# Two graph layers on one core: scatter loads issued by the sync engine, and the work between the layers done chunk by chunk

### What does this kernel compute?

```python
h = maximum(_layernorm(x), 0)                      # layer 0
norm = where(degs > 0, rsqrt(degs), 0)[:, None]    # degs: edges per destination
agg = _segment_sum((h * norm)[src] * edge_w[:, None], dst)
x = x + (agg * norm) @ weight.T + b
h = maximum(_layernorm(x), 0)                      # layer 1, edge_attr is (400000, 32)
msg = relu(h[src] + edge_attr @ We + be)
x = x + relu((h + _segment_sum(msg, dst)) @ W1 + b1) @ W2 + b2
```

### Which lines change?

The three loads of `ea_out` in each iteration are issued by SP, after the fifth row spread of the iteration, and no longer by ACT. ACT's last staging of scatter slots moves from inside the last rounds to behind them. Between the layers POOL adds the bias of one chunk and then clears the same columns of the upper half of `agg`, chunk after chunk, where it had waited for all matmuls and had cleared the half in one piece. PE turns the rows of a chunk three chunks behind its matmuls, in three PSUM banks of their own, where it had turned all of them after the last chunk, through four banks; ACT's copies of them stand inside the loop of deviations. ACT stages the indices of layer 1 ahead of that loop.

```diff
+        def ht_bank(n):
+            return ps[0:D, (4, 6, 7)[n % 3], :]
+        def turns_of(chunk):
+            return [n for n in range(HT_T) if chunk * CHC < (n + 1) * GROUP4 <= (chunk + 1) * CHC]
         def halves(n):
...
                              .partition_broadcast(P)).then_inc(b_lo_loaded[g % SLOTS], 16)
+            def load_scatter(b):
+                count = min(SPI, SSEC - SPI * b) if isinstance(b, int) else SPI
+                wait(sp, scattered, 16 * TILES * SPI * b)
+                sp.sem_inc(turn, 1)
+                for u in range(count):
+                    sp.dma_start(ea_out[:, u, :], ea_flat[SPI * b + u]).then_inc(ea_out_loaded, 16)
...
                         spread_rows(i - 1, g)
+                        if g == SLOTS:
+                            load_scatter(i - 1)
             sp.wait_ge(zeros_ready, 1)
...
-                    pool.wait_ge(mid_mm, NMG)
-                    nc.gpsimd.memset(agg[D:, :], 0.0).then_inc(half_zeroed, 1)
-                    pool.wait_ge(half_zeroed, 1)
+                    upper = agg[D:, 0:N].rearrange("f (p c) -> f p c", c=NC)
                     pool.wait_ge(ld_par, 16 * LOADS)
...
                         pool.wait_ge(own_ready, c + 1)
+                        wait(pool, half_zeroed, c)
                         nc.gpsimd.tensor_tensor(tbl3[:, cs, :], hbuf[:, cs, :],
...
                                                 ALU.add).then_inc(chunk_ready, 1)
+                        pool.wait_ge(chunk_ready, CH + c + 1)
+                        nc.gpsimd.memset(upper[:, :, cs], 0.0).then_inc(half_zeroed, 1)
+                    nc.gpsimd.memset(agg[D:, N:], 0.0).then_inc(half_zeroed, 1)
...
+                def keep_own(chunk):
+                    aggc = agg[0:D, 0:N].rearrange("f (p c) -> f c p", c=NC)
+                    for n in turns_of(chunk):
+                        act.wait_ge(ht_mm, n + 1)
+                        nc.scalar.copy(aggc[:, n * GROUP4:(n + 1) * GROUP4, :],
+                                       ht_bank(n)[:, 0:GROUP4 * NP].rearrange("f (c p) -> f c p", p=NP)).then_inc(ht_ev, 1)
                 def root(c):
...
                         root(c - 1)
+                    if L == 1 and c >= 4:
+                        keep_own(c - 4)
                 root(CH - 1)
+                if L == 1:
+                    for c in range(CH - 4, CH):
+                        keep_own(c)
             deviations(0)
...
                 nc.scalar.copy(stage_slot[:, 0:count * TILES], rel_f[:, bass.ds(n * TILES, count * TILES)]).then_inc(slot_staged, 1)
-                for u in range(count):
-                    act.dma_start(ea_out[:, u, :], ea_flat[n + u]).then_inc(ea_out_loaded, 16)
...
                         stage_next(i)
-                    if beat == 6 and within(i, 1, NB):
+                    if beat == 6 and within(i, 1, NB - 1):
                         stage_scatter(i + 1, late)
...
             first_rounds_in_parts(act, first_layer)
-            deviations(1)
+            stage_scatter(NB + 1, True)
             act.wait_ge(layer_done, 1)
...
                 stage_columns(s, SL * TPR + s * TILES)
-            aggc = agg[0:D, 0:N].rearrange("f (p c) -> f c p", c=NC)
-            for n in range(HT_T):
-                act.wait_ge(ht_mm, n + 1)
-                nc.scalar.copy(aggc[:, n * GROUP4:(n + 1) * GROUP4, :],
-                               ps[0:D, n % 4, 0:GROUP4 * NP].rearrange("f (c p) -> f c p", p=NP)).then_inc(ht_ev, 1)
+            deviations(1)
...
                     dve.wait_ge(own_ready, CH)
-                    dve.wait_ge(half_zeroed, 1)
+                    dve.wait_ge(half_zeroed, CH + 1)
                     link(mul(xres[:, :, :], xres[:, :, :], mean[:, :].unsqueeze(2).to_broadcast([NP, NC, D]), ALU.add))
...
                     pe.wait_ge(w0c_ready, 1)
+                    def turn_own(chunk):
+                        pe.wait_ge(own_ready, chunk + 1)
+                        for n in turns_of(chunk):
+                            if n >= 3:
+                                pe.wait_ge(ht_ev, n - 2)
+                            for c in range(GROUP4):
+                                last = nc.tensor.transpose(ht_bank(n)[:, c * NP:(c + 1) * NP], hbuf[:, n * GROUP4 + c, :],
+                                                           ident[0:NP, 0:NP])
+                            last.then_inc(ht_mm, 1)
                     for n in range(NMG):
...
                         last.then_inc(mid_mm, 1)
-                    pe.wait_ge(own_ready, CH)
-                    for n in range(HT_T):
-                        if n >= 4:
-                            pe.wait_ge(ht_ev, n - 3)
-                        for c in range(GROUP4):
-                            last = nc.tensor.transpose(ps[0:D, n % 4, c * NP:(c + 1) * NP], hbuf[:, n * GROUP4 + c, :],
-                                                       ident[0:NP, 0:NP])
-                        last.then_inc(ht_mm, 1)
+                        chunk = (n + 1) * MG // CHC - 1 - 3
+                        if (n + 1) * MG % CHC == 0 and chunk >= 0:
+                            turn_own(chunk)
+                    for chunk in range(CH - 3, CH):
+                        turn_own(chunk)
                     pe.wait_ge(ht_ev, HT_T)
...
```

### Where does the old version spend its time?

How to read it: one execution, slowest core, us unless ns; L and a number is a source line. 1 busy time by engine, 2 the same in 40 slices (tenths; PEclk the granted TensorE clock), 3 DMA queues, 4 the chain that set the end, 5 groups by cost and what they waited for, 6 DMA issues and landing times.

```text
span 5300.5 us, 201837 instructions
## 1 busy us (share of the span) xinstructions
PE 4312.6 (81%) x71174; PEld 3573.6 (67%) x71174; DVE 3673.2 (69%) x6083; ACT 3325.8 (63%) x13887; POOL 3803.4 (72%) x3727
## 2 busy tenths in 40 slices
PE   1277777777777777777777758999999999999999
PEld 1267777777677777676767656777777777777775
DVE  8788888888888888888888854444444444444443
ACT  5498988999899989888989832333333333333332
POOL 4277777777777777777777747777777777777774
PEclk8699898888899889989998969999999999999999
DMA  1343344444344433323323325444444444444443
GB/s 65 130 116 113 115 115 115 109 114 115 113 114 116 110 88 84 81 82 85 85 81 85 86 74 128 111 111 112 111 112 111 111 111 111 112 111 112 112 111 78
DMA packets 530594, 550.73 MB, mean 104 GB/s; under 512 B 121200, under 2 KB 492048, under 8 KB 529527
## 3 DMA queue, kind: packets, MB, share of 16 engines
q1 hardware_dynamic: 369093, 430.11, 27.8%
q0 software_dynamic: 116800, 94.44, 9.0%
q10 hardware_dynamic: 44640, 25.42, 1.8%
HBM read 457.36 MB, written 92.22 MB: 104 GB/s over the span
## 4 chain that ended last, share of the span: by engine, by line
PE 40%; ACT 24%; POOL 16%; issue 11%; DMA 3%; DVE 3%; ACTq 2%; SPq 0%; POOLq 0%; DVEq 0%
POOL slot_attributes L657 12%; ACT xres L786 12%; PE ps L1598 9%; PE ps L1609 7%; ACT ea L796 7%; PE ps L1591 5%; PE ps L1595 4%; ACT cells_more L786 3%; POOL g L620 3%; PE ps L1482 3%; PE ps L1491 2%; PE ps L1577 2%; PE ps L1484 2%; DMA slot_attributes<-g,stage_slot 2%; DVE ea L937 2%
## 5 line engine op out<-in xcount | busy, mean ns | idle before, releaser
L620 POOL DMA_INDIRECT g<-table,stage x2100 | 2080.0, 990 | 808.4 <-issue 565.3
L657 POOL DMA_INDIRECT slot_attributes<-g,stage_slot x1550 | 1620.0, 1045 | 493.3 <-issue 465.2
L786 ACT ACTIVATE xres<-xres,quad 128x98 f32<-128x98 bf16 x4160 | 1179.7, 447 | 0.1
L1533 PE MATMUL ps<-rows 128*64 128x64 f32 x20384 | 871.3, 239 | 193.4 <-DVE rows L1191 192.9
L796 ACT ACTIVATE ea<-ps,rows 128x64 f32<-128x64 f32 x4368 | 986.6, 369 | 38.1 <-PE ps L1533 36.1
L866 ACT ACTIVATE relw<-ps 128x448 f32<-128x448 f32 x434 | 237.1, 546 | 1219.3 <-PE ps L1598 1110.7
L1533 PEld LDWEIGHTS ps<-rows 128*64 128x64 f32 x20384 | 779.5, 151 | 246.4 <-DVE rows L1191 229.7
L1544 PE MATMUL ps<-rel_b,ea 128*64 128x112 f32 x8736 | 681.3, 284 | 262.5 <-ACT ea L796 259.8
L1544 PEld LDWEIGHTS ps<-rel_b,ea 128*64 128x64 f32 x8736 | 544.2, 149 | 323.5 <-ACT ea L796 313.2
L904 DVE TENSOR_TENSOR rel_b<-ps,rows 128x784 f32<-128x784 f32 x728 | 701.8, 964 | 31.9 <-PE ps L1544 30.8
L1598 PEld LDWEIGHTS ps<-rows 128*64 128x64 f32 x12152 | 425.7, 137 | 242.7 <-issue 222.2
(11 more groups left out here) (196 smaller groups left out, 6459.9 us busy)
## 6 DMA issues: line engine op xcount, KB each, us to landing
rows<-cell_rows SPq DMA_DIRECT2D x1162, 224.0 KB
slot_attributes<-g SPq DMA_DIRECT2D x62, 784.0 KB
relw<-slot_attributes SPq DMA_DIRECT2D x434, 112.0 KB
g<-table,stage POOLq DMA_INDIRECT x2100
ea<-in_edge_attr_dram SPq DMA_DIRECT2D x315, 80.0 KB
g<-in_edge_attr_dram ACTq DMA_DIRECT2D x310, 80.0 KB
slot_attributes<-g,stage_slot POOLq DMA_INDIRECT x1550
table<-rows SPq DMA_DIRECT2D x20, 312.5 KB
```

What stands on the lines that cost most here:

```text
L620: nc.gpsimd.indirect_dma_start(out=g[:, s, j, :], out_offset=None, in_=table_dram[L][:, :], in_offset=bass.IndirectOffsetOnAxis(ap=stage[: ...
L657: nc.gpsimd.indirect_dma_start(out=ea_dram[:, :], out_offset=bass.IndirectOffsetOnAxis(ap=stage_slot[:, c:c + 1], axis=0), in_=ea_out[:, u ...
L786: last = nc.scalar.mul(cells_kw[s % RING][:, j, v, :], cell_oh[:, k, :], kv_row[:, v, k:k + 1])
L1533: last = nc.tensor.matmul(found_p(g)[h * POS:(h + 1) * POS, n, :], lo_oh[:, HOT_AT[g], n, h, :], tab[:, h * HALF + g * GT + n, :], start=T ...
```

### What were the times without the change?

| | |
|---|---|
| median of 3 runs | 5307.8 us |
| profiled execution | 5302.82 us, span 5300.5 us |
| busy share of the span | PE 81%, DVE 69%, ACT 63%, POOL 72% |
| mean granted TensorE clock | 0.925 |
| layer 0, 200 to 1700 us | POOL busy 1125.19 us of 1500 |
| layer 0, 1700 to 2900 us | POOL busy 918.30 us of 1200 |
| chain that ended last | PE 40%, ACT 24%, POOL 16%, issue 11%, DMA 3%, DVE 3%, ACTq 2% |

### What was expected?

The prediction took POOL, nearly full, to bound layer 0, and PE's matmuls, clearing, bias, store and reload to form the path between the layers. Sum: 5308 - 40 - 10 = 5258 us; predicted 5260 us, 5225 to 5300.

### What happened to the run time?

Change in run time: -0.98%.

The changed kernel takes 5258.7 us (median of 4 runs, 5253.67 to 5261.46) against 5310.27 us for the kernel before beside it, 51.6 us less (a ratio of 0.9902, 95% interval 0.9885 to 0.992). The profiled execution has a span of 5251.9 us, 48.6 us less than before. Two later comparisons of the same two kernels gave 0.9911 (0.9897 to 0.9926) and 0.99 (0.9883 to 0.9916).

A forecast was written before the change was run, and what follows sets the result against it.

The forecast's parts named there:

- Main cause: Layer 0: moving the three loads to SP takes 1.35 us off ACT each iteration; POOL then limits, 40 us gained.
- the bound of layer 0: Layer 0: gain limited to what POOL waited for, 0.65 us an iteration, at most 68 us over 104 iterations.
- POOL's smaller waits: Layer 0: POOL's waits besides the 28.4 us for ACT's staging; with them about 44 us of 1900.
- The 40 us taken: Layer 0: gain counted as two thirds of the 68 us bound, 40 us.
- the late reload: Between the layers: the last SP load holds back the reload of xres, which sets DVE's start, by about 4 us.
- it is ACT's time that counts: Layer 0: with the loads on SP, the 1.35 us of issuing come off ACT in every iteration.
- The strongest way to a slower kernel: Layer 0: SP's load lands after POOL's gathers, POOL waits 1 us in each of 104 iterations, about 5350 us; slower: 0.07.
- the stretch between the layers: Between the layers: bias and clearing go under the matmuls, last bias ends near 3152 us instead of 3163, 10 us gained.
- 10.76 and 29.89 us off the tail: Between the layers: POOL's clearing, 10.76 us, and bias of nine chunks, from 29.89 us in all, go under PE's matmuls.
- 11 us of turns: Between the layers: turning rows costs about 1.7 us a chunk, so PE's stage grows by some 11 us.
- DVE's operations waiting behind POOL's: Between the layers: DVE's short operations will wait behind POOL's; no size given.
- a term put at nothing: After the last bias: store, reload and layer 1 stay as they were, no gain counted.

### Why was the prediction right?

The forecast was 5260 us, 5225 to 5300; measured were 5258.7 us. The sign, the engine that sets layer 0 and the size of the whole were right. That the sum came within 2 us is luck: in layer 0 and between the layers, terms that were too high and too low made up for each other.

**Main cause, right: ACT's issuing of the scatter loads made POOL wait, and POOL sets layer 0.** I had said that ACT loses 1.35 us an iteration to issuing the three loads, that POOL is nearly full, and that therefore only POOL's own waits can be won, 68 us at most and likely 40. With SP's loads alone the kernel took 5259.3 us against 5303.1 for the one before it and 5253.2 for the whole change in the same comparison: 44 of 50 us. (That kernel also has ACT's last staging behind its rounds, which was not run apart; it acts at the end of layer 0 only.) With the loads back on ACT and the rest of the change kept, POOL waited again, 27.8 us above its constant in two stretches of together 2100 us. In the profiles of the kernels before and after, one iteration from 500 to 1700 us goes from 27.32 to 26.77 us. Summed over POOL's rows, its waits above the constant 0.31 us between two indirect DMAs go from 13.5 us to none, 0.31 us an iteration at 44 iterations; and one indirect DMA goes from 1.045 to 1.034 us at the mean, times 20 in an iteration another 0.22 us. Together 0.53 of the 0.55 us. From 2000 to 2900 us the waits fall by 11.2 us in 33 iterations, 0.34 us, and the DMAs take 0.003 us more each: 0.28 us an iteration is what is left (27.40 to 27.12). The waits are the steady part, about 29 us in all from 500 to 3000 us; the DMAs' own time moves both ways, and why is open.

**Misread, and made up for: the bound of layer 0.** The forecast added POOL's smaller waits to the 28.4 us for ACT and got 44 us of 1900, 68 us in 104 iterations. Those smaller ones are at most 0.3 us each, the constant that stands before every indirect DMA, and could not be won. Above 0.31 us there were 23.7 us in that stretch, 0.34 us an iteration and 36 us in 104. The 40 us taken (two thirds of 68 would be 45), 36 after the late reload told below, are more than the waits could give. That 39.0 us were measured is in part luck: the waits above the constant gave about 29 us, and the shorter DMAs some 8 us more in this profile (10 us in the first stretch, less 2 us in the second).

**Right, and tested in part: it is ACT's time that counts.** With 2.37 us of idle work put on ACT where the issues had stood, SP still loading, the ratio was 0.9985 (0.9983 with only the work between the layers changed), and POOL waited up to 2.3 us for ACT's staging again. With 0.97 us of it the kernel took 5260.7 us, against 5253.2 us without. The issues had held ACT 1.8 us, between the two, and a filler of that length was not run. The strongest way to a slower kernel, loads that land after POOL's gathers, did not come: POOL's longest idle time from 1000 to 2900 us was 0.3 us.

**Only a size was off: the end of layer 0.** The forecast gave 4 us for the last SP load that holds back the reload of `xres`, the rows that DVE needs between the layers. In the profile SP had issued its fifth row spread at about 2998.7 us, stood until the scatters had landed, and loaded at 3009.94 us:

```profile
3009.94 0.33 SPq L505 DMA_DIRECT2D g<-in_edge_attr_dram  x1
3010.31 1.52 SPq L497 DMA_DIRECT2D rows<-cell_rows  x2
3011.87 0.43 SPq L529 DMA_DIRECT2D idx<-sources  x1
3012.34 0.33 SPq L531 DMA_DIRECT2D xres<-x_kept  x1
...
3014.37 0.69 DVE L1213 TENSOR_SCALAR rows<-rows,lo_col 128x896 f32<-128x896 bf16 x1 [6.21 <-DMA rows<-cell_rows]
...
3023.84 9.44 PE L1717 MATMUL ps<-w0T,agg 128*125 128x65 f32 x40 [1.37 <-DVEq L1412]
3043.31 0.50 DVE L926 TENSOR_TENSOR msg<-ps,norm 125x325 f32<-125x325 f32 x1 [20.43 <-DMA xres<-x_kept]
```

DVE waited 6.21 us for the rows behind that load, which elsewhere come far ahead. The reload could have gone out some 7 us sooner: DVE's third mark of that round, which frees the last row slot, ended at 3004.3 us. It was argued from the trace, and not run. The 39.0 us of layer 0 are what is left after it. The last two rows show why it matters: PE began the matmuls between the layers at 3023.84 us, 52.2 us earlier than before (3076.04), but DVE stood 20.43 us until `xres` had come, 31 us after its issue, and began only 40.1 us earlier than before (3043.31 against 3083.45).

**Mis-sized, and balanced by luck: the stretch between the layers.** I expected a chunk to grow by 1.7 us for its turns. It grew from about 4.6 to 9.70 us, because turning three chunks behind closes a ring of waits between PE, ACT and DVE; I had counted PE's work and not whom it waits for. With the turning put behind all chunks a chunk took 4.98 us, and the stretch from the reload to layer 1's first load 102.3 us instead of 126.6. From the reload to the last bias the forecast had 14 us less (10, and the 4 of the late reload); measured were 5.5 us less. The terms that it priced give more than the 10 us: 10.76 and 29.89 us off the tail, less one chunk's bias, 11 us of turns and the 4 us, leave some 23 us. The other 13 us stood, without a price, for DVE's operations waiting behind POOL's; where DVE waited, it was for PE (4.41 us in a chunk). What made up for it was a term put at nothing: the table's reload went out 4.8 us after the last bias where it had been 10.1 us, 5.3 us less. Together with smaller differences that is the 11.2 us measured from the reload of `xres` on. With only the work between the layers changed the kernel took 5309.3 us against 5317.6.

**Where the spread lies.** The kernel with SP's loads alone gave a ratio of 0.9958 in one comparison and 0.9913 in another, and why is open. Had the whole change been measured only where it gave 0.9958, it might have come out near 0.994, some 5277 us, still inside the range.

### What carries over to other kernels?

When an engine is full and waits only a little for another that is nearly full, the gain of unloading the other is bounded by the full engine's own waits: sum what lies above its constant gap (0.31 us here), and expect about that much per iteration. A DMA issue costs an engine more than its rows show; read it from the bracket of the next instruction (1.81 us here for three issues with rows of 1.35 us). Before work is interleaved "a few chunks behind", follow the waits once round: if the buffer that it writes is emptied by an engine that first waits for the next chunk, the pipeline has become a ring.

### What did the hardware show that was not expected?

**POOL's clearing held a small DVE operation until it was over.** In the kernel with SP's loads alone, POOL still cleared the half of `agg` in one piece. Timeline, POOL and DVE:

```profile
3079.21 10.76 POOL L637 MEMSET agg<- 64x12800 f32 x1 [52.00 <-PE ps L1693]
...
3080.20 0.81 DVE L935 TENSOR_REDUCE rstd<-rows 125x10 f32<-125x640 f32 x1
3081.04 8.95 DVE L936 TENSOR_SCALAR rstd<-rstd 125x10 f32<-125x10 f32 x1
3081.12 8.87 DVE L1406 RECIPROCAL rstd<-rstd 125x10 f32<-125x10 f32 x1
3090.05 2.20 DVE L1038 SCALAR_TENSOR_TENSOR rows<-xres,rstd 125x640 f32<-125x640 f32 x1
```

DVE's operation on 10 elements, 0.17 us elsewhere, took 8.95 us and ended at 3089.99 us, 0.02 us after the clearing. The Trainium skill, SBUF — State Buffer, section "Who interferes with whom", says that a VectorE operation in a two-port mode and a GpSimd operation exclude each other for the whole instruction; this trace agrees in that the wait ends with the clearing; in which mode the operation ran, no run shows. Not every DVE operation was held: the reduction at 3080.20 us, in the clearing's second microsecond, took its usual 0.81 us. With the clearing cut into pieces of 1.15 us and the turning behind, a chunk took 4.98 us, so the pieces cost DVE little.

**A gather's instruction on POOL is held by DVE's additions too.** The first gathers of layer 1, in the changed kernel, now meet DVE's two long additions, which before were over by then:

```profile
3120.09 6.82 DVE L926 TENSOR_TENSOR xres<-xres,mean 125x6400 f32<-125x6400 f32 x1 [3.21 <-POOL agg L654]
3124.10 3.68 POOL L636 DMA_INDIRECT g<-table,stage  x1 [4.11 <-DMA table<-rows]
3126.95 6.82 DVE L926 TENSOR_TENSOR xres<-xres,rows 125x6400 f32<-125x6400 f32 x1
3128.08 6.53 POOL L636 DMA_INDIRECT g<-table,stage  x1 [0.30 <-issue]
3134.91 0.94 POOL L636 DMA_INDIRECT g<-table,stage  x1 [0.30 <-issue]
```

The gathers end at 3127.78 and 3134.61 us, 0.87 and 0.84 us after the additions' ends at 3126.91 and 3133.77 us, where a gather alone takes 0.94 us. The first one's last 0.87 us ran beside the second addition, so it is not the whole of a gather that an addition holds. It cost the start of layer 1 nothing visible, since that waits for the table's reload. In layer 0, in all profiles, POOL's DMAs that overlap DVE's bf16 addition of 128x1225 took 0.42 to 0.54 us more at the mean than the usual 0.97 us. There is one in each iteration, always at the same place in it; no run moved it, so that the addition is the cause is argued. If it is, with POOL full it is part of what layer 0 now takes.

**POOL's bias was slow only beside DVE.** The ten biases took 29.89 us in the kernel before, but their shortest took 1.52 us and their longest 8.12 us; chunk by chunk each takes 1.53 to 1.55 us. The long ones ran beside DVE's two additions (8.04 and 8.05 us there, 6.82 us each in the changed kernel, where the bias was over by then). The sum of a row group that runs beside another engine's long operations is not the price of the work.
